# Two graph layers on one core: small 128-column weight tiles written as pairs of 64-column tiles

### What does this kernel compute?

```python
def attention_layer(x, adj):                  # N = 8192, D = 64, all f32
    h = lorentz_linear(x, W, b, scale)        # and q, k = two more of them, of h
    att = adj * sigmoid((2 + 2 * qm @ k.T) / att_scale + att_bias)
    support = att @ h
    inner = -support[:, :1] ** 2 + sum(support[:, 1:] ** 2)
    return support / sqrt(clip(abs(inner), 1e-8))

def mean_layer(X, adj):
    h_neigh = (adj @ X + X) / (sum(adj, axis=1) + 1)
    out = relu(concat([X, h_neigh]) @ W + b)
    return out / norm(out)

x = layernorm(x + attention_layer(x, adj))
x = layernorm(x + mean_layer(x, adj))
```

### What does the change do?

Each of the three places made one matmul with 128 weight columns into 128 partitions of PSUM; it now makes two with 64 weight columns each, into the lower and the upper 64 partitions.

```diff
@@ fold_support
                 for t in range(T):
-                    mm = pe.matmul(misc[:, t * D:(t + 1) * D], sup_t[:, t * P:(t + 1) * P], fold[:, :],
-                                   start=True, stop=True)
+                    for o in (0, D):
+                        mm = pe.matmul(misc[o:o + D, t * D:(t + 1) * D], sup_t[:, t * P + o:t * P + o + D], fold[:, :],
+                                       start=True, stop=True)
@@ self_linear
                 for k in range(T // 2):
-                    mm = pe.matmul(misc[:, k * 2 * D:(k + 1) * 2 * D], x1_t[:, k, :], w_lin[:, 0:2 * D],
-                                   start=True, stop=True)
+                    for o in (0, D):
+                        mm = pe.matmul(misc[o:o + D, k * 2 * D:(k + 1) * 2 * D], x1_t[:, k, o:o + D],
+                                       w_lin[:, 0:2 * D], start=True, stop=True)
@@ linear
                 for t in range(T):
-                    mm = pe.matmul(z_of(i)[:, t, :], nb_t[:, i, t * P:(t + 1) * P], w_lin[:, 2 * D:3 * D + 1],
-                                   start=True, stop=True)
+                    for o in (0, D):
+                        mm = pe.matmul(z_of(i)[o:o + D, t, :], nb_t[:, i, t * P + o:t * P + o + D],
+                                       w_lin[:, 2 * D:3 * D + 1], start=True, stop=True)
```

### Where does the old version spend its time?

One profiled execution on the slowest core, in us unless ns is written; L12 is line 12 of the kernel. 1 busy time (PEld: TensorE's weight loads), 2 busy tenths in 40 slices (PEclk: granted clock), 3 DMA queues, 4 the chain that ended last, 5 costly groups with the idle time before them and its releaser, 6 DMA issues.

```text
span 1503.5 us, 23859 instructions
## 1 busy us (share of the span) xinstructions
PE 1452.8 (97%) x9056; PEld 620.5 (41%) x9056; DVE 888.2 (59%) x1640; ACT 844.9 (56%) x1538; POOL 307.1 (20%) x680
## 2 busy tenths in 40 slices
PE   7897999999999999999999999999999999999994
PEld 6553444444444434344433434333333333333342
DVE  5777777666665656565564646445555454444377
ACT  3767777766665656565554545444444443444267
POOL 4433303213030303030110303003020030030357
PEclk9979999999999999999999999999999999999997
DMA  9434788779786968686876878677777777877881
GB/s 316 147 112 168 256 296 323 264 272 336 258 336 234 360 250 341 255 330 258 318 285 263 329 287 344 239 294 311 284 309 279 289 311 281 311 290 288 328 357 43
DMA packets 61848, 419.16 MB, mean 279 GB/s; under 512 B 7074, under 2 KB 11363, under 8 KB 11493
## 3 DMA queue, kind: packets, MB, share of 16 engines
q1 hardware_dynamic: 61734, 417.64, 73.1%
HBM read 415.52 MB, written 2.10 MB: 278 GB/s over the span
## 4 chain that ended last, share of the span: by engine, by line
PE 87%; issue 6%; DVE 4%; POOL 2%; ACT 1%; DMA 0%; POOLq 0%; SPq 0%; DVEq 0%; ACTq 0%
PE bank L349 28%; PE bank L295 14%; PE bank L374 14%; PE bank L298 14%; PE bank L361 14%; PE bank L383 1%; POOL one_and_x L914 1%; DVE h L755 1%; PE bank L397 1%; POOL degree L901 1%; DVE neighbour_t L727 0%; POOL relu_sums L907 0%; PE bank L391 0%; DVE q_row_swapped L764 0%; DVE x_of_row L765 0%
## 5 line engine op out<-in xcount | busy, mean ns | idle before, releaser
L538 ACT ACTIVATE bank<-bank,score_constants 128x512 f32<-128x512 f32 x1024 | 707.9, 749 | 564.3 <-PE bank L298 563.8
L644 DVE TENSOR_TENSOR product<-bank,adjacency_ring 128x512 f32<-128x512 f32 x1024 | 664.4, 689 | 292.4 <-ACT bank L538 291.6
L349 PE MATMUL bank<-product,h 128*64 128x512 f32 x2048 | 484.4, 594 | 0.0
L295 PE MATMUL bank<-q_stack,k_stack 128*64 128x512 f16 x2048 | 395.4, 382 | 8.0 <-DVE product L644 8.0
L298 PE MATMUL bank<-q_row_swapped,k_stack 128*64 128x512 f16 x2048 | 393.9, 381 | 0.0
L727 DVE TENSOR_TENSOR neighbour_t<-bank,neighbour_t 128x512 f32<-128x512 f32 x136 | 94.0, 691 | 283.5 <-PE bank L374 283.5
L374 PE MATMUL bank<-adjacency_ring,one_and_x 128*64 128x512 f32 x1088 | 255.1, 593 | 0.0
L361 PE MATMUL bank<-adjacency_ring,one_and_x 128*64 128x512 f32 x960 | 225.9, 592 | 0.0
L349 PEld LDWEIGHTS bank<-product,h 128*64 128x64 f32 x2048 | 144.6, 138 | 195.2 <-issue 150.3
L858 POOL TENSOR_TENSOR work_a<-support_nat 128x256 f32<-128x256 f32 x16 | 9.8, 614 | 1006.9 <-ACT support_nat L497 1006.9
L295 PEld LDWEIGHTS bank<-q_stack,k_stack 128*64 128x64 f16 x2048 | 116.5, 110 | 162.1 <-issue 65.1
(11 more groups left out here) (115 smaller groups left out, 668.0 us busy)
## 6 DMA issues: line engine op xcount, KB each, us to landing
adjacency_ring<-adj_sq SPq DMA_DIRECT2D x392, 1024.0 KB, 6.9
x_of_row<-x_nat SPq DMA_DIRECT2D x16, 128.0 KB, 4.5
x<-product SPq DMA_DIRECT2D x16, 128.0 KB, 1.7
neighbour_t<-x_t SPq DMA_DIRECT2D x1, 1560.0 KB
neighbour_t<-x_t SPq DMA_DIRECT2D x2, 260.0 KB
w_rows_sb<-w_rows SPq DMA_DIRECT2D x1, 193.0 KB, 12.9
w_folded<-wqk_t SPq DMA_DIRECT2D x1, 32.5 KB
w_folded<-w_t SPq DMA_DIRECT2D x1, 16.2 KB
```

Of the source, the lines that this page charges most:

```text
L295: pe.matmul(to[o:o + D, :], kst[:, c + o:c + o + D], q1[:, i * S:(i + 1) * S], start=True, stop=False)
L349: mm = pe.matmul(acc_sup[o:o + D, :], h[:, j * T + t, :], prod[s % 2][:, t, :], start=k == 0 and t < 2, stop=k == NB - 1 and t >= 2)
L538: act.activation(of[:, :], of[:, :], ACT.Sigmoid, bias=cst[:, 6:7], scale=cst[:, 5:6]).then_inc(att_ready[t], 1)
L644: dve.tensor_tensor(prod[s % 2][:, t, :], score_bank(s, t)[:, :], ring[:, slot(n), t, :], ALU.mult)\
```

### How fast was the old version?

| | before |
|---|---|
| time, median of 3 runs | 1508.72 us |
| profiled execution: time / span | 1505.33 / 1503.5 us |
| TensorE matmul busy | 1452.8 us (97%), 9056 instructions |
| VectorE, ScalarE, GpSimd busy | 888.2, 844.9, 307.1 us |
| granted TensorE clock, mean | 0.987 |
| the fold's group (L383) | 128 passes, 17.7 us |
| the self linear's group (L397) | 64 passes, 11.4 us |
| the tail linears' group (L410) | 128 passes, 19.4 us, from 1437.3 to 1488.8 us |

### What was predicted before the run?

The prediction took TensorE to bound the main part; folds 5.8 us, self linears 1.6 and the last tail linears about 0.6 summed to 8 us, so 1508.7 becomes about 1501 us, 8 times in 10 between 1496 and 1506.

### What happened to the run time?

Change in run time: -1.2%.

The kernel with the change takes 1487.84 us, the median of 4 runs (1486.95 to 1491.55), against 1507.91 us for the kernel before in the runs beside it (1505.31 to 1510.07, 4 runs). The ratio is 0.9879 with a 95% interval of 0.9860 to 0.9899: 18.2 us less, between 15.2 and 21.1.

The account below looks back on a forecast made before the run.

Parts of the forecast that it names:

- TensorE sets the end in the main part: Main part: TensorE, busy 97%, bounds it; what folds and self linears give up between score matmuls comes off the end.
- I estimate 85 ns a pair: Fold's 64-column pairs, 64 moving columns: 8 pairs take 0.68 us, 0.36 less than 1.04; sixteen folds give 5.8 us.
- about 105 ns: The turn, L391: an overlapping pair of 64-column passes with 128 moving columns costs this, read from its busy times.
- 0.71 to 0.61 us: Self linear, same moving width as the turn (L391): its group falls to the turn's time, 16 times, 1.6 us.
- the waits: Tail's linears mostly give nothing: TensorE waits 0.58 us for VectorE's addition before a linear, and a shorter linear lengthens that.
- the 0.6 us: Tail: only the last linears, whose results VectorE then waits for, lie on the path and give about this much.
- The way to slower: Fold's 16 passes at 76 ns each take 1.21 us, 0.17 more; end about 1511.5 us; slower had chance 0.06.

### Why was the prediction right in direction and less than half the size?

**What made the kernel faster.** Two things, both on TensorE, which is busy in 1248.7 of 1250 us of the main part. First, a 128-column matmul group between 64-column ones costs time at its borders, whatever the number of its passes: the group ahead is held 97 ns longer, the second pass starts 48 ns late, the way out takes 93 ns more than a pass, and the next score pair 24 ns more, 262 ns for each fold. The self linear pays 315 ns, because its second pass is 101 ns late and not 48 (213 against 112). These border costs stayed the same to 1 ns when the fold's weight tile was cut from 128 to 80 columns (the rest of its result left out). Second, the rate: a 128-column f32 pass goes out every 112 ns because loading its weights takes that long (80 columns: 72 ns), while a pair of 64-column passes, one in each half of the array, goes out every 58 ns. A fold thus gives 262 + 8 x 112 - 8 x 58 = 694 ns (692 measured between starts), a self linear 326 ns of which 315 are borders, and 16 of each 16.3 us. Border costs are (262 + 315) x 16 = 9.2 us of it, the rate 7.1 us.

**That both are real was shown by taking them apart.** With the self linear alone in pairs, whose rate hardly changes (109 against 112 ns), the stretch of 15 block rows shrank by 4.89 us. With the fold alone in pairs it shrank by 10.38 us, and the kernel took 1492.72 us against 1505.38. With every second matmul of the fold left at 128 columns, half the rate gain was there and the borders about doubled: the same stretch grew by 1.11 us, and the kernel took 1507.05 us, ratio 1.0003. With the fold in 64 columns but all of it in one half (the other half of its result left out), the stretch was 6.92 us longer than with pairs, so the two halves do work at the same time, and that is worth 0.46 us a block row.

**What failed.** The forecast had the place and the direction right and its sum too small. Three of its terms failed: what the neighbours of the changed groups give back, which it put at nothing (3.9 us); the time of a pair in the fold, 85 ns for 58 (3.5 us); and the self linear's gain, taken from busy times (1.7 us). A fourth, in the tail, came out by luck.

**TensorE sets the end in the main part: right.** Every ns between the starts came off: 15.30 us in a stretch of 15 block rows, where the differences from start to start add up to 15.27. What feeds TensorE, the adjacency loads and the products, kept up.

**"I estimate 85 ns a pair" for the fold: mis-sized, 58 ns.** The estimate started from the turn, "about 105 ns" a pair with 128 moving columns, and came down by 20. (Its own working, 333 ns for three further pairs, gives 111; from start to start the trace of before has 109.) A pair with 64 moving columns goes out every 58 ns. Eight pairs make 0.46 us and not 0.68, 0.22 us a fold, 3.5 us in all.

**The cost at the borders: the term that was missing.** The sum replaced the group's own slot and took its neighbours as fixed. The group ahead (1814 to 1717 ns) and the score pair behind (240 to 216) gave another 121 ns, 32 times, 3.9 us. This was to be read before the change. In the kernel before, the group ahead of the first fold and the next one behind it are:

```profile
159.32 1.91 PE L349 MATMUL bank<-product,h 128*64 128x512 f32 x8
...
163.95 1.88 PE L349 MATMUL bank<-product,h 128*64 128x512 f32 x8
165.66 0.38 PE L295 MATMUL bank<-q_stack,k_stack 128*64 128x512 f16 x2
```

The fold starts at 161.16, so the first of them holds TensorE 1.84 us for its eight passes, and the second, with no wide group behind it, 1.71. The busy times, 1.91 and 1.88, hide it.

**"0.71 to 0.61 us" for the self linear: read from the wrong number.** Those are busy times, and they run on to the end of the last pass, 0.07 us past the start of the next group before and 0.19 us after. Between starts it is 0.64 to 0.44 us, 0.20 and not 0.10, 1.7 us in all.

**The tail: the waits right, the 0.6 us luck.** The forecast let the linears' gain vanish in the wait for VectorE, except at the last ones. With the linears alone in pairs the kernel took 1503.12 us, ratio 0.9992 (0.9979 to 1.0005), and TensorE's wait for VectorE rose from 8.6 to 16.6 us in place of the time saved. From the first linear to the last it took 1.0 us less, but that came off the first five block rows of the tail, where TensorE had no wait before (2.90 us a block row five times, then 2.18 three times, 3.39 and 3.56). The last linear got shorter (1.97 to 1.14 us) and the end didn't move: from its start to the end of the span it is 16.2 us with either form. So the term is near in size, at a place that gave nothing.

**The sum.** 8.0 + 3.5 + 3.9 + 1.7 + 0.4 = 17.5 us, within the measured 15.2 to 21.1. What is left of the middle, 18.2, is no more than the noise of the kernel's start, which also made the trace of after 0.9 us shorter ahead of the first fold.

**The way to slower didn't come.** It priced the fold's 16 passes at 76 ns each, the turn's busy time divided by its passes. That holds the tail of the last pass, so it isn't the rate; the 16 passes went out at 29 ns each.

The Trainium skill, "TensorEngine Tiling (Array Packing)", section Key Properties, says that a change of the tiling mode, not of the tile alone, drains TensorE. The traces agree, and give the size that it doesn't state: 262 to 315 ns for a change there and back. "TensorE: Matmul & The Clock Gate", section LDWEIGHTS (loading the stationary operand) of the Trainium skill, has a weight load take its columns divided by 1.2, in ns; the 40 ns for 48 columns agree. The first of these, weighed beside the stretched group ahead of the fold, could have brought the missing term into the forecast.

### What carries over to other kernels?

Where TensorE sets the time and works in a stream of 64-column pairs, write small 128-column matmuls as pairs as well, even where the passes themselves get no faster: a lone wide group cost 0.26 to 0.32 us at its borders here, and mixing widths inside a group paid about that again. Where TensorE waits for another engine, as in most of this tail, it gives next to nothing. Put the pair into both halves: two passes in one half took turns, 58 ns each, where a pair in both took 58 ns together. Read the price of a group from start to start and include its neighbours, since a busy time holds the tail of the last pass and doesn't hold what its neighbours wait.

### What did the runs show that was not expected?

- A 128-column f32 weight tile with 64 moving columns is bound by its weight load, 0.83 ns a column plus about 5 ns. Cutting columns (128 to 80) shortens a pass from 112 to 72 ns. The fold needs its 128 columns, and halving them into pairs gives 58 ns for the same 128.
- The late second pass of a wide group comes after the time of its weight columns and its moving columns together, at 0.83 ns each: 128 and 64 give 160 ns, 80 and 64 give 120, 128 and 128 give 213, and these are the three measured gaps. An estimate from the three, which no run took apart: there a weight load and the pass before it don't overlap, and from the third pass on they do. So the border costs grow with the moving columns, and not with the weight columns.
- The two halves of the array keep their own time. Sixteen passes in one half left the halves about 0.1 us further apart (0.52 us for a pair of scores against 0.41), for all steps until a 128-column group made them meet, which then cost 0.14 us more. Being out of step costs nothing by itself: the pairs still started every 0.216 us. And across the halves TensorE didn't keep to the order of the program: a score matmul that comes behind all 16 passes of the fold started ahead of the last two of them.
- Within a pair the second half starts 3 ns or about 30 ns behind the first, and a 128-column group resets it to 3. The slots are the same in both cases, 437 ns for the self linear with gaps of 3 and 106 and with gaps of 31 and 78.
